# Graph attention: logit tiles made by one VectorE clamp and an accumulating DMA, with the edge scatter spread over two stages

**Profiler page.** How to read it: one execution, slowest core, us unless ns; L and a number is a source line. 1 busy time by engine, 2 the same in 40 slices (tenths; PEclk the granted TensorE clock), 3 DMA queues, 4 the chain that set the end, 5 groups by cost and what they waited for, 6 DMA issues and landing times. The chain is left out here.

```text
span 7067.2 us, 64067 instructions
## 1 busy us (share of the span) xinstructions
PE 3863.7 (55%) x22801; PEld 2291.2 (32%) x22802; DVE 4195.5 (59%) x4408; ACT 2725.7 (39%) x3720; POOL 3450.8 (49%) x2713
## 2 busy tenths in 40 slices
PE   2111111110528889488895788877887455444544
PEld 1111101110424445244452444544333233332332
DVE  1434443332789998699986999965999512111113
ACT  1000000000438887388883888831666311111111
POOL 1888788887058830488403884000000256555552
PEclk6555555555769999799997999988888656666565
DMA  9222222222953332233322333243211112111111
GB/s 326 1 7 18 21 15 7 0 0 28 343 194 122 124 102 73 90 116 116 123 75 82 121 112 108 90 143 105 92 66 66 37 38 43 39 40 40 41 41 22
DMA packets 363335, 570.34 MB, mean 81 GB/s; under 512 B 168174, under 2 KB 246028, under 8 KB 358927
## 3 DMA queue, kind: packets, MB, share of 16 engines
q1 hardware_dynamic: 185086, 495.29, 20.7%
q0 software_dynamic: 174720, 69.73, 9.6%
q10 hardware_dynamic: 3216, 1.23, 0.1%
HBM read 451.64 MB, written 114.40 MB: 80 GB/s over the span
## 5 line engine op out<-in xcount | busy, mean ns | idle before, releaser
L313 POOL DMA_INDIRECT counts<-plcell_add,plcell_slot x806 | 1309.0, 1624 | 434.1 <-issue 236.6
L1522 POOL DMA_INDIRECT emxg<-xtab,emsrc x832 | 807.9, 971 | 573.0 <-DVE emsrc L1564 306.9
L396 DVE TENSOR_REDUCE plnlow<-plsame 128x13 f32<-128x1664 bf16 x62 | 117.1, 1888 | 1033.9 <-DMA counts<-plcell_add,plcell_slot 1033.8
L329 PE MATMUL plrows<-ident,plcell 128*128 128x128 f32 x806 | 185.9, 421 | 947.3 <-DVE plsame L388 946.6
L1607 PE MATMUL emps_m<-emwe,emfeatT 128*128 128x384 f32 x416 | 291.3, 797 | 689.9 <-ACT emfeatT L1546 358.7
L644 ACT ACT_TABLE_LOAD x1 | 1.3, 1283 | 1708.0 <-PE mtps L632 1708.0
L1513 POOL IOTA emlocal_id<- 128x128 f32 x1 | 0.2, 238 | 1255.8 <-POOLq L1052 1255.8
L1574 DVE TENSOR_TENSOR emsame<-emlocal_id,emrow 128x512 f32<-128x512 f32 x208 | 144.0, 693 | 724.3 <-DMA plbase_row<-slot_base 510.1
L1546 ACT ACTIVATE emfeatT<-emps_f 128x128 f32<-128x128 f32 x208 | 57.7, 277 | 1217.2 <-remote 682.2
L329 PEld LDWEIGHTS plrows<-ident,plcell 128*128 128x128 f32 x806 | 161.3, 224 | 980.4 <-DVE plsame L388 979.6
L1042 PE MATMUL ga0psE<-ident,ga0logit 128*128 128x128 f32 x2500 | 356.6, 286 | 197.1 <-DVE ga0logit L925 174.9
(11 more groups left out here) (320 smaller groups left out, 9520.2 us busy)
## 6 DMA issues: line engine op xcount, KB each, us to landing
counts<-plzeros SPq DMA_DIRECT2D x32, 1250.0 KB
mthalf<-counts SPq DMA_DIRECT2D x50, 800.0 KB, 10.1
log_counts<-mtlogs SPq DMA_DIRECT2D x25, 1600.0 KB
ga0near<-log_counts SPq DMA_DIRECT2D x50, 800.0 KB
ga1near<-log_counts SPq DMA_DIRECT2D x50, 800.0 KB
ga2near<-log_counts SPq DMA_DIRECT2D x50, 800.0 KB
ginhalf<-counts SPq DMA_DIRECT2D x50, 800.0 KB, 7.1
dotlogs<-log_counts SPq DMA_DIRECT2D x25, 1600.0 KB, 6.7
```

The costliest lines, as they stand in the source:

```text
L313: nc.gpsimd.indirect_dma_start(counts[t % 2][:, :], bass.IndirectOffsetOnAxis(ap=cell_slot[:, g % 2, j:j + 1], axis=0), cell_add[:, g % 2, ...
L329: last = nc.tensor.transpose(rows[:, j * P:(j + 1) * P], cell[:, g * G + j:g * G + j + 1].to_broadcast([P, P]), ident[:])
L396: step(nc.vector.reduce_sum(nlow[:], same[:], axis=AX.X))
L1522: nc.gpsimd.indirect_dma_start(xg[:, h, t, :], None, xtab[:, :], bass.IndirectOffsetOnAxis(ap=src[:, h, t:t + 1], axis=0)).then_inc(gather ...
```

**Old kernel.**

| | before |
|---|---|
| median of 3 runs | 7068.72 us (7061.39 to 7082.82) |
| profiled execution's own time | 7069.18 us |
| its span | 7067.2 us |
| PE / DVE / ACT / POOL busy | 55% / 59% / 39% / 49% |
| DMA: moved, mean rate | 570.34 MB, 81 GB/s |

**Computes.**

```python
def _gat_layer(x, src, dst, W, a_src, a_dst, b):
    h = (x @ W).reshape(N, H, C)                   # 4 heads of 24
    alpha_s = jnp.einsum('nhc,hc->nh', h, a_src)
    alpha_d = jnp.einsum('nhc,hc->nh', h, a_dst)
    e = jax.nn.leaky_relu(alpha_s[src] + alpha_d[dst], 0.2)
    m = jax.ops.segment_max(e, dst, num_segments=N)
    ex = jnp.exp(e - m[dst])
    den = jax.ops.segment_sum(ex, dst, num_segments=N)
    msg = h[src] * (ex / (den[dst] + 1e-16))[:, :, None]
    return jax.ops.segment_sum(msg, dst, num_segments=N).reshape(N, H * C) + b
...
for l in range(3):
    x = jax.nn.relu(_gat_layer(x, src, dst, W[l], att_src[l], att_dst[l], bias[l]))
```

**Modification.**

- VectorE makes each logit tile of each run with one tensor_scalar from the source row: add the destination's bias, then maximum with a second per-destination value (`low_bias`). No ScalarE pass and no scalar_tensor_tensor remain.
- The log counts are added to the tile in SBUF by a DMA of GpSimd with `accum_op=add`, straight from HBM, for each of the 300 tiles of a layer; TensorE waits for those DMAs. The mask tiles in SBUF and their loads by SyncE go.
- GpSimd issues these DMAs and its edge scatter from one queue, the scatter spread over the runs. Eight of the 62 scatter groups now run in the stage that makes the tables; 18 are left in each attention layer.
- VectorE does all five clamps of the next run first and the maxima after them.

```diff
-LAYER_GROUPS = ((0, 21), (21, 42), (42, 62))
+TABLE_GROUPS = (0, 8)
+LAYER_GROUPS = ((8, 26), (26, 44), (44, 62))
...
+            make_tables(nc, a, ident, halves_rows, log_counts, edges)
...
+        scatter, _ = edge_scatter(nc, ctx, a, edges, "mts", *TABLE_GROUPS)
         with nc.Block() as block:
+            @block.gpsimd
+            def _(pool):
+                for _ in scatter(pool):
+                    pass
+
...
                                              stage[:, k, t - i * G, :], None).then_inc(scattered[k], 16)
+                yield t
         for k in range(STAGES):
             pool.wait_ge(scattered[k], 16 * G * len(range(k, count, STAGES)))
 
-    return run
+    return steps, count * G
...
-        M_BUFS = 6
         LAG = 3
         HALF = NP // 2
         OUT = 7
-        BIAS_AT = (0, 1, 3, 5, 6)
+        COLS = 5
+        ADDED = (0, 1, 2, 3, 4)
...
-        dve_tiles = lambda r: (2, 3, 4) if r >= (NB - 1) * RUNS else ()
-        act_tiles = lambda r: tuple(q for q in range(BT) if q not in dve_tiles(r))
-        dve_count, act_count = [0], [0]
-        for r in range(len(runs)):
-            dve_count.append(dve_count[-1] + len(dve_tiles(r)))
-            act_count.append(act_count[-1] + len(act_tiles(r)))
+        steps_done = lambda r: scatter_steps * (r + 1) // len(runs)
...
         logit = sb("logit", [P, 2, BT, RW_MAX])
-        mask = sb("mask", [P, M_BUFS, RW_MAX])
...
+        low_bias = sb("low_bias", [P, 2, BT, HEADS])
...
-        scatter = edge_scatter(nc, ctx, a, edges, tag + "s", *LAYER_GROUPS[layer])
-
-        mask_loaded = [sem(f"mask_loaded{k}") for k in range(M_BUFS)]
+        scatter, scatter_steps = edge_scatter(nc, ctx, a, edges, tag + "s", *LAYER_GROUPS[layer])
...
-        act_biased, dve_biased, logit_ready, turned, exp_ready, prob_used = (
-            sem(n) for n in ("act_biased", "dve_biased", "logit_ready", "turned", "exp_ready", "prob_used"))
+        clamped, turned, exp_ready, prob_used = (sem(n) for n in ("clamped", "turned", "exp_ready", "prob_used"))
+        mask_added = [sem(f"mask_added{k}") for k in range(2)]
...
-            for c in range(CHUNKS):
-                for q in range(BT):
-                    n = (j * CHUNKS + c) * BT + q
-                    old = n - M_BUFS
-                    if old < 0:
-                        loads.append((-1 + (q + 9) / 100, 1, ("mask", j, c, q, None, 0)))
-                    else:
-                        oc, oq = divmod(old, BT)
-                        r = oc * HEADS + HEADS - 1
-                        by = (dve_biased, dve_count[r] + dve_tiles(r).index(oq) + 1) if oq in dve_tiles(r) else (act_biased, act_count[r] + act_tiles(r).index(oq) + 1)
-                        loads.append((first_unit[r - 1] + BIAS_AT[oq], 1, ("mask", j, c, q) + by))
-        loads.sort(key=lambda l: l[:2])
+                    loads.append((when, j, q, f, max(free, 0)))
...
-                for _, _, load in loads:
-                    if load[0] == "near":
-                        _, j, q, f, free = load
-                        wait(sp, max_done, free)
-                        sp.dma_start(near[:, f, :], log_counts[j * BW + q * P:j * BW + (q + 1) * P, f * HALF:(f + 1) * HALF]).then_inc(near_loaded[f], 16)
-                    else:
-                        _, j, c, q, biased, free = load
-                        if free:
-                            sp.wait_ge(biased, free)
-                        k, _ = mask_slot(j * RUNS + c * HEADS, q)
-                        first, width = RUN_FIRST[c] * P, RUN_TILES[c] * P
-                        sp.dma_start(mask[:, k, 0:width], log_counts[j * BW + q * P:j * BW + (q + 1) * P, first:first + width]).then_inc(mask_loaded[k], 16)
+                for _, j, q, f, free in loads:
+                    wait(sp, max_done, free)
+                    sp.dma_start(near[:, f, :], log_counts[j * BW + q * P:j * BW + (q + 1) * P, f * HALF:(f + 1) * HALF]).then_inc(near_loaded[f], 16)
 
             @block.gpsimd
             def _(pool):
-                scatter(pool)
+                scattering = scatter(pool)
+
+                def add_masks(r):
+
+                    j, c, h = runs[r]
+                    first, width = RUN_FIRST[c] * P, RUN_TILES[c] * P
+                    for i, q in enumerate(ADDED):
+                        row = (j * BT + q) * P
+                        pool.wait_ge(clamped, len(ADDED) * r + i + 1)
+                        pool.dma_start(logit[:, r % 2, q, 0:width], log_counts[row:row + P, first:first + width], accum_op=ALU.add).then_inc(mask_added[r % 2], 16)
+
+                add_masks(0)
+                done = 0
+                for r in range(len(runs)):
+                    if r + 1 < len(runs):
+                        add_masks(r + 1)
+                    while done < steps_done(r):
+                        next(scattering)
+                        done += 1
+                for _ in scattering:
+                    pass
 
...
-                    step = Chain(dve, col_steps, j * 4)
...
                     step(nc.vector.tensor_tensor(dst_bias[:, j % 2], att[:, tiles, HEADS:2 * HEADS], col[:, 1], ALU.subtract))
-
-                def add_bias(r, q):
+                    step(nc.vector.tensor_tensor(low_bias[:, j % 2], dst_bias[:, j % 2], least[:, tiles, :], ALU.add))
+
+                def clamp(r, q):
 
                     j, c, h = runs[r]
-                    width = RUN_TILES[c] * P
-                    k, uses = mask_slot(r, q)
+                    first, width = RUN_FIRST[c] * P, RUN_TILES[c] * P
                     if r >= 2:
                         dve.wait_ge(turned, run_end(r - 2))
-                    dve.wait_ge(mask_loaded[k], 16 * (uses + 1))
-                    nc.vector.tensor_scalar(logit[:, r % 2, q, 0:width], mask[:, k, 0:width], dst_bias[:, j % 2, q, h:h + 1], None, ALU.add).then_inc(dve_biased, 1)
-
-                def finish_logit(r, q):
-
-                    j, c, h = runs[r]
-                    first, width = RUN_FIRST[c] * P, RUN_TILES[c] * P
-                    if q in dve_tiles(r):
-                        dve.wait_ge(dve_biased, dve_count[r] + dve_tiles(r).index(q) + 1)
-                    else:
-                        dve.wait_ge(act_biased, act_count[r] + act_tiles(r).index(q) + 1)
-                    part = logit[:, r % 2, q, 0:width]
-                    nc.vector.scalar_tensor_tensor(part, src_row[:, h, first:first + width], least[:, j * BT + q, h:h + 1], part, ALU.max, ALU.add).then_inc(logit_ready, 1)
+                    nc.vector.tensor_scalar(logit[:, r % 2, q, 0:width], src_row[:, h, first:first + width], dst_bias[:, j % 2, q, h:h + 1],
+                                            low_bias[:, j % 2, q, h:h + 1], ALU.add, ALU.max).then_inc(clamped, 1)
...
-                for q in range(BT):
-                    finish_logit(0, q)
+                for q in ADDED:
+                    clamp(0, q)
                 dve.wait_ge(bias_loaded, 16)
                 for r, (j, c, h) in enumerate(runs):
                     run = r - j * RUNS
                     ahead = [n for n in range(MAXIMA) if max_run[n] == run] if j + 1 < NB else []
-                    for q in range(BT):
-                        if q < len(ahead):
-                            maximum(j + 1, ahead[q])
-                        if r + 1 < len(runs):
-                            if q < len(dve_tiles(r + 1)):
-                                add_bias(r + 1, dve_tiles(r + 1)[q])
-                            finish_logit(r + 1, q)
-                        if run == 0 and j and q == 1:
+                    if r + 1 < len(runs):
+                        for q in ADDED:
+                            clamp(r + 1, q)
+                    for i in range(HEADS):
+                        if i < len(ahead):
+                            maximum(j + 1, ahead[i])
+                        if run == 0 and j and i == 1:
                             output(j - 1)
                     if run == RUNS - 2 and j + 1 < NB:
                         columns(j + 1)
...
-                def add_bias(r, q):
-
-                    j, c, h = runs[r]
-                    width = RUN_TILES[c] * P
-                    k, uses = mask_slot(r, q)
-                    act.wait_ge(col_steps, 4 * (j + 1))
-                    if r >= 2:
-                        act.wait_ge(turned, run_end(r - 2))
-                    act.wait_ge(mask_loaded[k], 16 * (uses + 1))
-                    nc.scalar.activation(logit[:, r % 2, q, 0:width], mask[:, k, 0:width], ACT.Identity, bias=dst_bias[:, j % 2, q, h:h + 1]).then_inc(act_biased, 1)
...
-                for q in act_tiles(0):
-                    add_bias(0, q)
                 for u, (r, t) in enumerate(units):
                     j, c, h = runs[r]
-                    if r + 1 < len(runs):
-                        for q in act_tiles(r + 1):
-                            if t == BIAS_AT[q]:
-                                add_bias(r + 1, q)
...
```

(36 more changed lines are left out.)

**Estimate beforehand.** The prediction took TensorE to bound all blocks: 307 us gained over three layers, less 100 us for waits and about 20 us for the scatter, sum 190 us, giving 6880 us, range 6720 to 7600.

**Effect.** Run time went up by 10.4%.

| | before | after |
|---|---|---|
| median | 7065.06 us (7051.23 to 7092.33, 10 runs) | 7809.9 us (7778.02 to 7825.73, 10 runs) |
| ratio, 95% interval | | 1.1043 [1.1019, 1.1068] |
| span of the profiled execution | 7067.2 us | 7792.9 us |

What follows compares the result with a forecast made beforehand.

Steps and rivals of the forecast that it cites:

- the DMA term of the sum: In each layer: 200 MB at 357 GB/s take 560 us, fitting under TensorE's 678 us if accumulates cost what loads do.
- the strongest way to the other side: In each layer: accumulates also read their destination, 360 MB take 1010 us, DMA bounds, kernel about 7750 us; slower, chance 0.39.
- VectorE as the limit before, and its relief: In four of a layer's five blocks: logit tiles at 0.75 us for 1.31 cut VectorE's 161 us to about 120.
- Its issue: On GpSimd, per run: five issues of about 0.6 us and four scatters of 1.34, 8.4 us, fit in 11.3 us.
- The gain that TensorE's pace should have brought: In the layers: TensorE bounds all blocks, saving 102 us per layer, 307 over three, less 100 us for waits.
- The scatter beside the tables: In the table stage: scatter beside tables whose DMA share is already full costs about 20 us.

**Why the forecast of a gain was wrong.**

**The main cause is the time that an accumulating DMA takes on the DMA engines.** With each accumulate made a plain copy of the same bytes to the same place from the same queue, the kernel took 7031.97 us, 778 us less than the changed kernel's 7809.9 and 0.5% less than the kernel before. One accumulate of 0.55 MB filled the sixteen DMA engines for 2.85 us, one plain copy for 1.5 us. That is 191 GB/s for the accumulate by its source bytes, which are all that the profile counts in GB/s. With accumulates kept and only their width halved, the kernel took 7185.64 us.

**The step that failed** was the DMA term of the sum. It put 200 MB a layer at the 357 GB/s of the table stage, 560 us, and let it fit beneath TensorE's 678 us on the condition that an accumulate costs what a load does. Measured instead: 300 accumulates of 2.85 us are 855 us by themselves. The queues over the 990 us from the first layer's first exponential to its last:

```profile
q0 software_dynamic: 51673, 168.61, 87.6%
q1 hardware_dynamic: 5409, 30.73, 8.2%
```

The software queue filled the engines for 867 us, of which its 234 scatters took about 28, and the loads for the maxima for 81 (those of the layer's first block came before). Together these are 948 of the 990 us, a DMA share of 0.96. The bytes were right (HBM reads rose from 451.64 to 820.28 MB, 369 where three times 120 were forecast); the price per byte was not.

The prediction had named this as the strongest way to the other side, the destination read back through the same engines, with 1010 us a layer and 7750 us in all. The size was close, in part by luck: the layers became 667 us longer where that sum had 690, and another 65 us came from the later opening and the waits for the first accumulates, which it did not have. What was wrong was to give it the smaller chance, and to end the range at 7600, below its 7750: no row spoke for the cheap accumulate either. The Trainium skill, "Collectives: The Full Stack", in its section on the bandwidth ceiling, says of a collective's reduce-scatter that the add needs "**two source reads**" where a copy needs one, and gives 32.35 against 62.28 GB/s. The ratio here, 2.85 to 1.5, agrees; the second read itself is in no trace of this case, only its time. The Trainium skill, "DMA: Bandwidth & Descriptors", in its rules for kernel authors, says that an accumulate reads its destination and writes it later, which fits.

**VectorE as the limit before, and its relief: right.** The clamp took 0.81 us for the 0.75 forecast and the 1.31 before, and VectorE fell from 190 busy us in 200, or 1.53 us per unit (one source tile of one run), to 124, or 1.22 per unit, where 1.20 was forecast. ScalarE's work fell too. None of it reached the end of the kernel, because the DMA engines had become the limit.

**GpSimd: mis-sized, and yet not the cause.** Its issue was taken as 0.6 us, from another, plain load. An accumulate's issue keeps GpSimd busy for 1.06 us, 190.1 us for 180 of them; their records are longer, 1.83 us in mean, but overlap. That GpSimd isn't the pace was shown in three ways: a layer with 13 scatters for 234 was only 23 us shorter, at a DMA share of 1.00; accumulates of half the width, with the issue at 1.00 us, gave back 624 of the 778 us; and in the changed kernel GpSimd itself waited for VectorE's clamps, 161.6 us of 600. Timelines around one run's five logit tiles (start, duration, work, idle before), first GpSimd, then TensorE, of the changed kernel:

```profile
2505.09 5.39 POOL L861 DMA_DIRECT2D ga0logit<-log_counts  x5 [6.42 <-DVE ga0logit L909]
```
```profile
2507.44 0.77 PE L1009 MATMUL ga0psE<-ident,ga0logit 128*128 128x128 f32 x5 [3.58 <-DMA ga0logit<-log_counts]
2508.13 1.27 PE L996 MATMUL ga0psO<-ga0prob,hx 128*32 128x320 f32 x8
...
2516.66 0.77 PE L1009 MATMUL ga0psE<-ident,ga0logit 128*128 128x128 f32 x5
2524.58 1.33 PE L1009 MATMUL ga0psE<-ident,ga0logit 128*128 128x128 f32 x5 [7.15 <-DMA ga0logit<-log_counts]
2525.83 2.35 PE L996 MATMUL ga0psO<-ga0prob,hx 128*32 128x320 f32 x8
```

TensorE starts at 2507.44 us on one run's tiles, after a wait for them, and at 2524.58 on the next run's, whose five issues had ended at 2510.48. Between the two starts lie 17.1 us, and five transfers of 2.85 us are 14.3 of them; loads for the maxima and scatters share the engines. TensorE had nothing to do for 7.15 us. Afterwards five transposes took 1.33 us for 0.77 and eight matmuls 2.35 us for 1.27. The granted clock tells why:

```profile
2495.00:2510.00 15.00, 11.42 (x84) 6.47 (x80) 6.33 (x10) 6.02 (x8) 7.96 (x8) 0.99 0.96 205
...
2524.60:2528.20 3.60, 3.60 (x14) 1.55 (x15) 0.00 (x0) 0.79 (x1) 3.24 (x5) 0.50 1.04 209
```

It is 0.50 behind that wait, the lower of its two levels, for 0.99 ahead of it; from 2300 to 2500 us its mean is 0.85, where the kernel before had 0.93. Idling for the DMA thus cost TensorE some speed as well.

**The gain that TensorE's pace should have brought: wrong even without the accumulate.** The sum expected TensorE's pace to bring 102 us a layer, a third of it lost to waits. With plain copies the three layers gained 82 us together, 27 each. The same two timelines of that kernel show what remains:

```profile
2416.35 3.21 POOL L861 DMA_DIRECT2D ga0logit<-log_counts  x5 [2.43 <-DVE ga0logit L909]
```
```profile
2423.26 0.77 PE L1009 MATMUL ga0psE<-ident,ga0logit 128*128 128x128 f32 x5
2428.05 1.29 PE L1009 MATMUL ga0psE<-ident,ga0logit 128*128 128x128 f32 x5 [4.02 <-DMA ga0logit<-log_counts]
```

The clamps of this run began at 2414.36 us, when TensorE left the buffer, and their tiles were ready at 2428.05, 13.7 us later. TensorE needs about 10 us for the run in the other buffer, so it waits 4. The DMA share is 0.83 from 2300 to 2500 us of this kernel, so the engines are not full; this reads as the chain of clamp, issue and transfer through two buffers. Leaving out one accumulate of five pointed the same way: it gave 21 us a block where the engines' time alone promised 34, at a share of 0.90 to 0.96. Whether a third buffer would win it back was not tried, so the chain is argued from traces and not shown.

**The scatter beside the tables: right in sign, somewhat too small.** 20 us were set down. With that part alone the kernel before became 27 us slower, ratio 1.0037 [1.0014, 1.006]. The first layer opened 29 us later and the layers gave 12 back. The cause of the late opening is not so much the full DMA share as GpSimd's tail. In the changed kernel the last log ended near 1995 us, 5 us later than before, but GpSimd still issued scatters of that stage until 2021, and VectorE waited 34.88 us for the next stage to begin, where it had waited 7.07.

**What to carry to other kernels.**

An add moved into a DMA takes the work off VectorE and puts about twice the transfer on the DMA engines, so sum the accumulates at twice their bytes (here 2.85 us for 0.55 MB, against 1.5 plain) before asking whether they fit. A tile fetched once and used four times turns into four fetches when the DMA does the adding, and the two factors multiply. A share of 1.00 at 215 GB/s where plain transfers show 357 is a sign that the engines do work which the GB/s doesn't count; and before engines stand full, look at the time from a buffer's release to its next tile being ready, against what the consumer needs for the other buffer.

**What the runs showed of the hardware.**

- An accumulating DMA from HBM into SBUF of 0.55 MB filled the engines for 2.85 us, one of half the bytes for 1.7 us: about half a microsecond did not go with the bytes.
- The issue of an accumulate kept GpSimd busy for 1.06 us (190.1 us for 180), that of a plain copy of the same shape for 0.58 us (130.1 us for 225). At half the width it was still 1.00 us (79.3 us for 79), at a DMA share of 0.85, so this goes neither with the bytes nor with full DMA engines. The accumulates' records, 1.83 us in mean, overlap, and are not GpSimd's time.
